# A feed-forward block spread over four macro steps, its bias row added a layer earlier, and square roots at the head of a step

## The chip, the cores and the metric

The kernel runs on one NeuronCore of one Trainium2 chip, written directly against the engines: every engine has its own instruction list, and the lists meet only at semaphores. The engines are named as in the profile: PE (matrix product) with its weight loads PEld, DVE (vector), ACT (activations), POOL (here it only issues gathers) and SP (it issues the plain DMAs). The metric is the device time of one execution in microseconds.

## The reference

A graph with 6250 nodes and 200000 edges, sorted by destination, goes through three graph-attention layers with 8 heads of 32 columns. For each edge there is a logit from its source, its destination and, in the first two layers, its 16 edge features; a softmax is taken over the edges that share a destination; the sources' rows, weighted by it, are summed by destination. Between the layers stand a relu, residual sums and layer norms. Behind the third layer each node passes a feed-forward block:

```python
out = agg.reshape(N, HEADS * HEAD_DIM) + xn @ W_res + bias
out = layer_norm(out, ln2_g, ln2_b)
ff = gelu_tanh(out @ ffn_w1 + ffn_b1) @ ffn_w2 + ffn_b2
return out + ff
...
x = _layernorm(x + _L1_gnn_ref(...))
```

with widths 256, 1024 and 256, all in float32.

## The kernel before

A setup phase sorts out indices and weights, a phase projects the input nodes, and then `edges` runs three times, as layers l = 0, 1 and 2. In each, the edges go through in 104 macro steps of 16 tiles of 128 edges (`MACROS`, `G`). `body(M)` is written once for each engine, and its order in the code is the order of that engine's instructions.

For each macro step POOL issues 16 gathers (L833), each of 128 rows of the node table in HBM, into one of three slots of `gbuf`; it may go on to step M once PE has finished the sums of step M - 3. ACT builds two one-hot matrices, `onehot` (L848, L854) for the sums of the next step and `onehot_t` (L863, L867) for the logits of the step after that, and takes the exponentials (L873 to L877). DVE adds the gathered source terms to the logits (`alpha`, L1294), runs the scans for the maxima, takes the differences (L1344), weighs the gathered rows (L1269) and adds PE's sums to the windows' accumulators (L1280).

PE's list in one step reads: two of the eight `sums`, turn the logits; two sums, move the ends; two sums, move the carries; one sum, turn the maxima; one sum, and at the end `logits` of step M + 2. Each of the moves waits for a piece of DVE's chain on step M + 1, and `logits` waits for `onehot_t`.

The destinations lie in 49 windows of 128 nodes. A window is complete about every 2.12 steps (`ready_macro`, `RANK_AFTER`). In layer 2 it then passes a front in the two steps behind (`begun`, `going`): maxima and factors, the rows and their variance, a square root (L953), the normalised rows (L959), and a transposition by PE into `o_t` (L1125, L967). Two windows make a duo. Three steps after the second one is complete comes an up step (`UP_AT`): eight column blocks of `o_t` times `w1` (L1147) in four pairs, each followed by two gelus on ACT (L978). The next step is the down step (`DOWN_AT`): for both windows a bias row through `ones1` (L1155), the scaled residual through `diag` (L1157), and eight products with `w2` (L1165). The step after that is the sum step (`SUM_AT`): `last_sums` adds `x1` and takes the variance (L1455 to L1460), `last_root` takes its square root (L984), and one step later the rows are normalised and stored. So of 4.25 steps on average one is an up step and one a down step; below, a step with none of the three is called free. ACT loads a table whenever exp, sqrt and gelu take turns (ACT_TABLE_LOAD).

Of the kernel before, what the change touches and what calls it, by code (L numbers as in the profile page):

```python
# [14 lines left out]
P = 128  # L15
# [29 lines left out]
KT = F // P  # L45
# [38 lines left out]
def build(nc, A, out):  # L84
    with ExitStack() as ctx:
# [41 lines left out]
        m["brow2"] = sb("brow2", [1, F])  # L127
# [3 lines left out]
        with ExitStack() as early:  # L131
# [3 lines left out]
            m["wx"] = [sb_early(f"wx{l}", [P, KT, ROW + H]) for l in range(3)]  # L135
            m["wres"] = sb_early("wres", [P, KT, F])
# [10 lines left out]
def setup(nc, sem, A, m, d, psum):  # L147
# [6 lines left out]
    with ExitStack() as ctx:  # L154
# [49 lines left out]
        bias1 = sb("bias1", [1, 3, F])  # L204
# [8 lines left out]
        with nc.Block() as block:  # L213
            @block.sync
            def _(sp):
# [17 lines left out]
                for i, a in enumerate(("L1_gnn_bias", "L1_gnn_ln2_b", "L1_gnn_ffn_b2")):  # L233
                    sp.dma_start(bias1[:, i, :], A[a].rearrange("(a c) -> a c", a=1)).then_inc(w_in, 16)
# [85 lines left out]
            def _(dve):  # L320
# [127 lines left out]
                ch.inc(V.tensor_tensor(m["brow"][:, ROW + H:], psum[0:1, 1, 0:F], bias1[:, 0, :], ALU.add))  # L448
                ch.inc(V.tensor_tensor(m["brow2"][:, :], bias1[:, 1, :], bias1[:, 2, :], ALU.add))
# [156 lines left out]
def edges(nc, sem, A, m, d, psum, l, out=None):  # L606
# [5 lines left out]
    link_in = [sem(f"link_in{b}" + n_) for b in range(2)]  # L612
    tab_in = [sem(f"tab_in{b}" + n_) for b in range(2)]
# [7 lines left out]
     proj_used, x1_ready, x1_out, res_mm, res_ready, res_out) = (  # L621
        sem(k + n_) for k in ("x_in", "x_used", "y_ready", "var_ready", "sd_ready", "scale_ready", "h_ready", "h_tr",
                              "h_t_ready", "proj", "row_ready", "row_out", "proj_used", "x1_ready", "x1_out",
                              "res_mm", "res_ready", "res_out"))
    (own_in, own_used, res_in, res_used, x1_in, dm_ready, f_ready, on_ready, o_tr, o_t_ready, o_t_used, up, gelu,
     down, sum_ready, var2_ready, sd2_ready, scale2_ready, out_ready, stored, w_in, fb_mm, fold_ready) = (
        sem(k + n_) for k in ("own_in", "own_used", "res_in", "res_used", "x1_in", "dm_ready", "f_ready", "on_ready",
# [16 lines left out]
    with ExitStack() as ctx:  # L644
# [43 lines left out]
        if l == 2:  # L688
# [15 lines left out]
            o_t = sb("o_t", [P, KT, 2 * P])  # L704
# [28 lines left out]
        with nc.Block() as block:  # L733
            @block.sync
            def _(sp):
# [31 lines left out]
                def store_nodes(i):  # L767
                    n = node_window(ENG.SP, i)
                    if l == 1:
                        sp.wait_ge(x1_ready, i + 1)  # L770
                        sp.dma_start(node_rows(d["x1"], n), x1[:, :]).then_inc(x1_out, 16)
# [15 lines left out]
                def load_duo(k):  # L787
                    if k >= 1:
                        sp.wait_ge(sum_ready, 2 * k)
                    for i in duo_ranks(k):  # L790
                        sp.dma_start(x1[:, i % 2, :], node_rows(d["x1"], node_window(ENG.SP, i))).then_inc(x1_in, 16)
# [7 lines left out]
                for M in range(MACROS + 10):  # L799
# [39 lines left out]
            def _(act):  # L839
# [122 lines left out]
                def front_turned(i):  # L962
                    act.wait_ge(o_tr, i + 1)
                    if i >= 2 and i % 2 == 0:
                        act.wait_ge(o_t_used, i // 2)
                    half = i % 2 * P
                    X.activation(o_t[:, :, half:half + P], psO.rearrange("p (k n) -> p k n", k=KT), ACT.Copy  # L967
                                 ).then_inc(o_t_ready, 1)

                def gelus(k, q):  # L970
                    n = len(duo_ranks(k)) * P
                    if k == 0 and q == 0:
                        act.wait_ge(fold_ready, 1)
                    if q == 0 and k >= 1:
                        act.wait_ge(down, 2 * k)
                    for c in (2 * q, 2 * q + 1):
                        act.wait_ge(up, FT * k + c + 1)
                        X.activation(g[:, c, 0:n], psum[:, pair_bank[c % 2], 0:n], ACT.Gelu_apprx_tanh,  # L978
# [609 lines left out]
```

## Time and profile before

| | us |
|---|---|
| median of 3 runs | 6778.78 (6774.16 to 6780.94) |
| profiled execution, device time | 6780.28 |
| its span, first to last instruction | 6778.6 |

The page gives the busy time of each engine. A view of stretches gives the same for any part of the span, with the clock granted to PE as a share of the full one; a view of lines gives, for each group of equal instructions, its busy time, the mean of one, and the idle time of its engine just before it with what ended it. Idle time before a gather that is put down to "issue" is the engine's own.

### The profile page before, as it was taken

The numbers are of one execution on the slowest core, as the hardware profiler recorded it, in microseconds if no ns is written. First come the engines' busy times: TensorE is split into PE (matmuls) and PEld (weight loads), VectorE is DVE, ScalarE is ACT, GpSimd is POOL, SyncE is SP. The second block draws the span as 40 slices with busy tenths as digits, with TensorE's granted clock in tenths as the row PEclk, the third lists the DMA queues.
The fourth block names the chain that finished last, engine by engine and source line by source line (L and its number), as shares of the span: only waits on it lengthen the run. The fifth ranks groups of instructions, "written<-read, shape, count | busy, mean of one in ns | idle before, by whom it ended". The sixth has DMA issues, their size and how long they took to land. (4 is left out here: it accounts for less than half of the span.)

```text
span 6778.6 us, 133209 instructions
## 1 busy us (share of the span) xinstructions
PE 5200.4 (77%) x31697; PEld 3849.3 (57%) x31697; DVE 4344.0 (64%) x11843; ACT 4149.9 (61%) x8211; POOL 4774.5 (70%) x5033
## 2 busy tenths in 40 slices
PE   2677777777777768787878788868888888888887
PEld 1455555555555545555555555645666666666665
DVE  3266666666666656666666666656676767666665
ACT  0556555555555456666666666656676666676675
POOL 1377777777777577777777777757777777777773
PEclk7888888888888878888888888777888888888888
DMA  6455555555555455555555555545555545555553
GB/s 99 132 148 148 150 148 149 149 147 151 147 151 147 116 152 156 158 157 158 158 157 158 157 158 155 160 124 144 142 147 145 140 143 144 143 141 144 142 148 84
DMA packets 514261, 982.42 MB, mean 145 GB/s; under 512 B 133351, under 2 KB 313105, under 8 KB 513534
## 3 DMA queue, kind: packets, MB, share of 16 engines
q0 software_dynamic: 240336, 676.91, 37.2%
q1 hardware_dynamic: 273198, 296.98, 14.8%
q8 instruction: 314, 5.14, 0.3%
q14 instruction: 413, 3.38, 0.2%
HBM read 926.23 MB, written 47.15 MB: 144 GB/s over the span
## 5 line engine op out<-in xcount | busy, mean ns | idle before, releaser
L833 POOL DMA_INDIRECT gbuf_e<-htab,src_t x4992 | 4741.6, 950 | 1889.4 <-issue 1505.0
L1074 PE MATMUL psum<-gbuf_e,onehot_e 128*128 128x264 f32 (+1 forms) x9984 | 3130.8, 461 | 83.0 <-DVE gbuf_e L1269 82.2
L1074 PEld LDWEIGHTS psum<-gbuf_e,onehot_e 128*128 128x128 f32 x9984 | 2165.5, 228 | 539.3 <-issue 90.7
L1269 DVE TENSOR_TENSOR gbuf_e<-gbuf_e,psum 128x1024 f32<-128x1024 f32 x1248 | 1494.3, 1215 | 210.3 <-ACT psum L873 195.9
L848 ACT ACTIVATE onehot_e<-iota,nd_t 128x128 f32<-128x128 f32 x4992 | 1496.2, 388 | 70.8 <-PE psum L1074 70.5
L1280 DVE TENSOR_TENSOR acc<-acc,psum 128x264 f32 (+1 forms) x2496 | 1062.9, 426 | 672.0 <-PE psum L1074 598.9
L1061 PE MATMUL psum<-a_dst,onehot_t_e 128*128 x14976 | 789.9, 170 | 81.9 <-issue 53.9
L1080 PE MATMUL psum<-ident,alpha_e 128*128 128x128 f32 x312 | 125.9, 403 | 915.2 <-DVE alpha_e L1299 912.1
L1061 PEld LDWEIGHTS psum<-a_dst,onehot_t_e 128*128 128x128 bf16 x14976 | 701.1, 100 | 213.2 <-issue 110.7
L863 ACT ACTIVATE onehot_t_e<-dl_e,pidx 128x2048 bf16<-128x2048 bf16 x312 | 621.4, 1992 | 242.1 <-DMA dl_e<-nd_dram 242.1
L873 ACT ACTIVATE psum<-dif_e 128x128 f32<-128x128 f32 x312 | 87.4, 280 | 1038.4 <-DVE dif_e L1344 999.6
L1080 PEld LDWEIGHTS psum<-ident,alpha_e 128*128 128x128 f32 x312 | 52.3, 168 | 1055.5 <-DVE alpha_e L1299 1048.7
L1294 DVE TENSOR_TENSOR alpha_e<-psum,gbuf_e 128x128 f32<-128x128 f32 x312 | 116.3, 373 | 820.4 <-DMA gbuf_e<-htab,src_t 819.6
L854 ACT ACTIVATE onehot_e<-onehot_e 128x2048 f32<-128x2048 f32 x312 | 595.9, 1910 | 9.9
L867 ACT ACTIVATE onehot_t_e<-onehot_t_e 128x2048 bf16<-128x2048 bf16 x312 | 595.7, 1909 | 9.2
L921 ACT ACTIVATE row_e<-psum 128x264 f32<-128x264 f32 x98 | 38.2, 390 | 398.9 <-PE psum L1109 398.8
L1093 PE MATMUL psum<-ident,mx_e 128*128 128x128 f32 x312 | 104.9, 336 | 183.2 <-DVE mx_e L1335 182.9
L1147 PE MATMUL psum<-o_t_e,w_e 128*128 128x256 f32 (+1 forms) x800 | 232.4, 442 | 7.0 <-ACT g_e L978 6.4
L1093 PEld LDWEIGHTS psum<-ident,mx_e 128*128 128x128 f32 x312 | 44.6, 143 | 302.4 <-DVE mx_e L1335 300.8
L1057 PE MATMUL psum<-webd,ea_e 128*128 128x64 f32 x832 | 163.9, 281 | 47.0 <-DMA ea_e<-in_ea_b 28.5
L1165 PE MATMUL psum<-w_e,g_e 128*128 128x256 f32 x784 | 192.3, 390 | 0.0
L1147 PEld LDWEIGHTS psum<-o_t_e,w_e 128*128 128x128 f32 x800 | 167.9, 223 | 35.8 <-ACT g_e L978 8.2
(250 smaller groups left out, 4895.2 us busy)
## 6 DMA issues: line engine op xcount, KB each, us to landing
dl_e<-nd_dram SPq DMA_DIRECT2D x312, 512.0 KB
gbuf_e<-htab,src_t POOLq DMA_INDIRECT x4992
ea_e<-in_ea_b SPq DMA_DIRECT2D x1664, 16.0 KB
link_e<-link_dram SPq DMA_DIRECT2D x312, 64.5 KB
htab<-row_e SPq DMA_DIRECT2D x98, 132.0 KB
link_dram<-link_s SPq DMA_DIRECT2D x13, 516.0 KB, 17.4
htab<-row_n SPq DMA_DIRECT2D x25, 264.0 KB
own_row_e<-htab SPq DMA_DIRECT2D x49, 132.0 KB
```

The lines of the kernel that those rows point to most:

```text
L833: pool.indirect_dma_start(out=gbuf[:, M % SLOTS, t, 0:ROW], out_offset=None, in_=d["htab"][l], in_offset=bass.IndirectOffsetOnAxis(ap=m["s ...
L848: last = X.activation(onehot[:, M % 2, t, :], m["iota"][:, :], ACT.Abs, bias=m["nd_t"][:, at:at + 1])
L854: X.activation(onehot[:, M % 2, :, :], onehot[:, M % 2, :, :], ACT.Relu, bias=1.0, scale=-1.0).then_inc(onehot_ready, 1)
L863: n = ch.inc(X.activation(onehot_t[:, b, :, :], dl[:, :, :], ACT.Abs, bias=m["pidx"][:, 0:1]))
L867: X.activation(onehot_t[:, b, :, :], onehot_t[:, b, :, :], ACT.Relu, bias=1.0, scale=-1.0).then_inc(onehot_t_ready, 1)
L1061: last = X.matmul(psA[:, t * H:(t + 1) * H], onehot_t[:, b, t, :], a3[:, bass.ds(w[t // J], 1), q, :].rearrange("p o h -> p (o h)"), start ...
L1074: last = X.matmul(psM[:, step % banks, 0:W], onehot[:, M % 2, t + j, :], gbuf[:, M % SLOTS, t + j, :], start=j == 0, stop=j == J - 1)
L1080: X.transpose(psT, alpha[:, :], m["ident"][:, :]).then_inc(turned, 1)
L1147: last = X.matmul(psum[:, pair_bank[c % 2], 0:n], w1[:, kk, c * P:(c + 1) * P], o_t[:, kk, 0:n], start=kk == 0, stop=kk == KT - 1)
L1165: last = X.matmul(psum[:, pair_bank[b], 0:F], g[:, c, b * P:(b + 1) * P], w2[:, c, :], start=False, stop=c == FT - 1)
L1269: V.tensor_tensor(rows, rows, exP[:, t, :].unsqueeze(3).to_broadcast([P, 4, H, C]), ALU.mult).then_inc(weighted, 1)
L1280: V.tensor_tensor(acc_of(w[s]), acc_of(w[s]), psM[:, step % banks, 0:W], ALU.add).then_inc(added, 1)
```

## The change

The bias row of the second product (`ln2_b` + `ffn_b2`) is no longer a matrix product in layer 2: `brow2` holds it in all partitions, and DVE adds it to `x1` in layer 1 (`node_sum`), before `x1` is stored. The eight column blocks of a duo are spread over two up steps, four in each; its two windows over two down steps, one in each; each piece stands behind one of PE's four moves. `last_sums` takes one window a step and stands ahead of `alpha` in DVE's list. The front spreads over three steps (`begun`, `going`, `turning`), and both square roots stand at the head of ACT's step. `o_t` has two buffers. All lasts a few steps longer at the end.

```diff
-UP_AT = {ready_macro(duo_ranks(k)[-1]) + 3: k for k in range(DUOS)}
-DOWN_AT = {M + 1: k for M, k in UP_AT.items()}
-SUM_AT = {M + 2: k for M, k in UP_AT.items()}
+UP_FIRST = {}
+for k in range(DUOS):
+    UP_FIRST[k] = max(ready_macro(duo_ranks(k)[-1]) + 4, UP_FIRST[k - 1] + 4 if k else 0)
+UP_AT = {M + a: (k, a) for k, M in UP_FIRST.items() for a in range(2)}
+DOWN_AT = {UP_FIRST[i // 2] + 2 + i % 2: i for i in range(WINDOWS)}
+SUM_AT = {M + 1: i for M, i in DOWN_AT.items()}
+OUT_AT = {UP_FIRST[k] + 5: k for k in range(DUOS)}
...
-                ch.inc(V.tensor_tensor(m["brow2"][:, :], bias1[:, 1, :], bias1[:, 2, :], ALU.add))
+                ch.inc(V.tensor_tensor(m["brow2"][:, :], m["brow2"][:, :], fb2[:, :], ALU.add))
...
+                def node_sum(i):
+                    dve.wait_ge(x1_ready, i + 1)
+                    V.tensor_tensor(x1[:, :], x1[:, :], m["brow2"][:, :], ALU.add).then_inc(x1_sum, 1)
...
-                    if l == 2 and M - 2 in RANK_AFTER:
-                        load_front(RANK_AFTER[M - 2])
+                    if l == 2 and M - 3 in RANK_AFTER:
+                        load_front(RANK_AFTER[M - 3])
                     if l == 2 and M - 1 in SUM_AT:
-                        load_duo(SUM_AT[M - 1])
-                    if l == 2 and M - 4 in SUM_AT:
-                        store_duo(SUM_AT[M - 4])
+                        load_sum(SUM_AT[M - 1])
+                    if l == 2 and M - 3 in OUT_AT:
+                        store_duo(OUT_AT[M - 3])
...
                 def last_body(M):
-                    begun, going = RANK_AFTER.get(M - 1), RANK_AFTER.get(M - 2)
-                    k_up, k_sum, k_out = UP_AT.get(M), SUM_AT.get(M), SUM_AT.get(M - 1)
+                    begun, turning = RANK_AFTER.get(M - 1), RANK_AFTER.get(M - 3)
+                    k_up, up_half = UP_AT.get(M, (None, 0))
+                    k_out = OUT_AT.get(M)
                     more = M + 1 < MACROS
 
-                    def gelu_pair(q):
+                    def gelu_part(q):
                         if k_up is not None:
-                            gelus(k_up, q)
-                    if going is not None:
-                        front_normal(going)
+                            gelus(k_up, 4 * up_half + q)
+                    if turning is not None:
+                        front_root(turning)
                     if k_out is not None:
-                        last_normal(k_out)
+                        last_root(k_out)
                     if more:
                         edge_distances(M + 1, 0, G // 2)
-                    if begun is not None:
-                        front_factors(begun)
-                    gelu_pair(0)
+                    gelu_part(0)
+                    if turning is not None:
+                        front_normal(turning)
...
                     if M + 2 < MACROS:
-                        node_onehot(M + 2, lambda: gelu_pair(3))
+                        node_onehot(M + 2, lambda: gelu_part(3))
                     else:
-                        gelu_pair(3)
+                        gelu_part(3)
                     if begun is not None:
-                        front_root(begun)
-                    if k_sum is not None:
-                        last_root(k_sum)
+                        front_factors(begun)
                     if more:
                         exponentials(M + 1)
...
-                def ups(k, q):
+                def ups(k, c):
...
+                    if c < 2 and k >= 1:
+                        pe.wait_ge(sum_ready, 2 * k - 1 + c)
+                    if c >= 2:
+                        pe.wait_ge(gelu, FT * k + c - 1)
...
-                        X.matmul(psum[:, pair_bank[b], 0:F], m["ones1"][:, :], m["brow2"][:, :], start=True, stop=False)
...
-                    if k_up is not None:
-                        ups(k_up, 0)
-                    if k_down is not None:
-                        downs_begin(k_down)
+                    def products(q):
+                        if k_up is not None:
+                            ups(k_up, 4 * up_half + q)
+                        if i_down is not None:
+                            downs(i_down, q)
...
-                    if l == 2 and going is not None:
-                        node_scale(going)
+                    if turning is not None:
+                        node_scale(turning)
                     if k_out is not None:
                         last_scale(k_out)
+                    if i_sum is not None:
+                        last_sums(i_sum)
...
-                    if begun is not None and l == 2:
-                        front_rows(begun, ns[begun])
+                    if going is not None and l == 2:
+                        front_rows(going, ns[going])
...
-                    if k_sum is not None:
-                        for i in duo_ranks(k_sum):
-                            last_sums(i)
+                    if begun is not None and l == 1:
+                        node_sum(begun)
```

Two places show what moves. The first is ACT at the end of a sum step that is also a window's `begun` step; `dif_e` are the differences whose exponential starts the next step, `sd_e` the roots. Before:

```order
L854 ACTIVATE onehot_e<-onehot_e 128x2048
L863 ACTIVATE onehot_t_e<-dl_e,pidx 128x2048
L867 ACTIVATE onehot_t_e<-onehot_t_e 128x2048
L953 ACT_TABLE_LOAD
L953 ACTIVATE sd_e<-var_e 128x1
L984 ACTIVATE sd_e<-var_e 128x2
L873 ACT_TABLE_LOAD
L873 ACTIVATE psum<-dif_e 128x128
L875 ACTIVATE gbuf_e<-dif_e 128x16x8
L877 ACTIVATE rr_e<-shift_e 128x8
```

and now, at the end of a step and the head of the next (line numbers are those of the changed file):

```order
L873 ACTIVATE onehot_t_e<-onehot_t_e 128x2048
L955 ACT_TABLE_LOAD
L955 ACTIVATE f_e<-dm_e 128x16
L879 ACTIVATE psum<-dif_e 128x128
L881 ACTIVATE gbuf_e<-dif_e 128x16x8
L883 ACTIVATE rr_e<-shift_e 128x8
L989 ACT_TABLE_LOAD
L989 ACTIVATE sd_e<-var_e 128x2
L854 ACTIVATE onehot_e<-iota,nd_t 128x128 x8
L983 ACT_TABLE_LOAD
L983 ACTIVATE g_e<-psum,fb1n_e 128x256
```

The roots and their table load have gone from ahead of the exponential to behind it; gelu's load follows eight `onehot_e` rows later, and one more load stands ahead of the factors `f_e`.

The second place is PE at the head of a down step; `brow` with `ones` is the bias row, `diag_e` the residual, `gbuf_e` with `onehot_e` the sums, `w_e` with `g_e` the products. Before:

```order
L1155 MATMUL psum<-brow,ones 128x256
L1157 MATMUL psum<-diag_e,o_t_e 128x128 x2
L1155 MATMUL psum<-brow,ones 128x256
L1157 MATMUL psum<-diag_e,o_t_e 128x128 x2
L1074 MATMUL psum<-gbuf_e,onehot_e 128x272 x4
L723 TENSOR_LOAD of
L723 ISA x4
L1080 MATMUL psum<-ident,alpha_e 128x128
L1165 MATMUL psum<-w_e,g_e 128x256 x4
L1074 MATMUL psum<-gbuf_e,onehot_e 128x272 x4
L723 TENSOR_LOAD of
```

and now, from the same head on:

```order
L1080 MATMUL psum<-gbuf_e,onehot_e 128x272 x4
L730 TENSOR_LOAD of
L730 ISA x4
L1086 MATMUL psum<-ident,alpha_e 128x128
L1162 MATMUL psum<-diag_e,o_t_e 128x128 x2
L1168 MATMUL psum<-w_e,g_e 128x256 x2
L1080 MATMUL psum<-gbuf_e,onehot_e 128x272 x4
L730 TENSOR_LOAD of
L730 ISA x4
L1090 MATMUL psum<-tails_e,headsel 8x34
L1131 MATMUL psum<-ident,on_e 128x128 x2
L1168 MATMUL psum<-w_e,g_e 128x256 x2
```

The step now begins with the sums; behind each move stands a quarter of one window's products, the residual with the first, and the bias row is gone.

## Rows read from the trace of the kernel before

**Rows 1.** the page's first line and its line of busy times by engine.

```profile
span 6778.6 us, 133209 instructions
PE 5200.4 (77%) x31697; PEld 3849.3 (57%) x31697; DVE 4344.0 (64%) x11843; ACT 4149.9 (61%) x8211; POOL 4774.5 (70%) x5033
```

**Rows 2.** stretches: layer 1, layer 2, the end; columns in its first line.

```profile
core 0: us, PE busy (x) PEld busy (x) DVE busy (x) ACT busy (x) POOL busy (x), PEclk, DMA share, GB/s
2372.00:4463.00 2091.00, 1658.69 (x10155) 1200.21 (x10156) 1407.27 (x3873) 1385.16 (x2699) 1581.72 (x1664) 0.83 0.57 157
4541.00:6720.00 2179.00, 1860.01 (x10937) 1397.24 (x10938) 1506.39 (x4201) 1468.82 (x2837) 1561.40 (x1641) 0.83 0.51 142
6720.00:6779.00 59.00, 38.84 (x169) 29.77 (x168) 20.72 (x65) 19.21 (x38) 0.00 (x0) 0.88 0.06 18
```

**Rows 3.** gathers in layer 1, in 68 steps of layer 2; layer 2's waits.

```profile
L833 POOL DMA_INDIRECT gbuf_e<-htab,src_t x1664 | 1581.7, 951 | 545.6 <-issue 498.9 <-POOLq L97 37.2 <-PE psum L1074 9.4
...
L833 POOL DMA_INDIRECT gbuf_e<-htab,src_t x1090 | 1037.2, 952 | 405.9 <-issue 332.1 <-PE psum L1074 73.9
...
POOL gbuf_e L833 <- PE psum L1074: 98.3, 40, 5.5
```

**Rows 4.** up, down, sum and free step; then 68 steps (as Rows 2).

```profile
5213.20:5237.30 24.10, 22.26 (x122) 16.96 (x120) 16.07 (x48) 17.56 (x34) 18.32 (x20) 0.86 0.51 143
5237.30:5260.30 23.00, 22.59 (x126) 17.45 (x126) 12.50 (x34) 14.98 (x28) 15.98 (x17) 0.85 0.60 176
5260.30:5279.60 19.30, 15.01 (x97) 10.80 (x96) 15.55 (x47) 12.82 (x25) 12.52 (x13) 0.88 0.41 113
5279.60:5297.70 18.10, 14.12 (x94) 10.28 (x92) 15.21 (x45) 11.87 (x27) 13.63 (x15) 0.75 0.43 116
...
5041.80:6484.50 1442.70, 1236.72 (x7266) 931.61 (x7266) 998.90 (x2794) 983.13 (x1892) 1037.03 (x1090) 0.83 0.51 143
```

**Rows 5.** waits in the 68 steps: total us, times, longest us.

```profile
ACT g_e L978 <- PE psum L1147: 69.0, 66, 5.0
...
DVE alpha_e L1294 <- DMA gbuf_e<-htab,src_t: 57.1, 23, 5.4
...
PE psum L1074 <- DVE gbuf_e L1269: 40.5, 16, 3.6
```

**Rows 6.** timeline at a sum step's end: start, us, engine, line, what.

```profile
5279.64 0.28 DVE L1344 TENSOR_TENSOR dif_e<-alpha_e,psum 128x128 f32<-128x128 f32 x1
...
5280.11 0.41 DVE L1455 TENSOR_TENSOR yy_e<-psum,x_e 128x256 f32<-128x256 f32 x1
...
5282.67 0.20 ACT L984 ACTIVATE sd_e<-var_e 128x2 f32<-128x2 f32 x1 [5.13 <-DVE var_e L1460]
...
5282.90 1.28 ACT L873 ACT_TABLE_LOAD   x1
...
5284.19 0.28 ACT L873 ACTIVATE psum<-dif_e 128x128 f32<-128x128 f32 x1
```

**Rows 7.** PE groups in the 68 steps: count, busy us, mean ns, idle before.

```profile
L1147 PE MATMUL psum<-o_t_e,w_e 128*128 128x256 f32 x512 | 151.6, 448 | 0.0
...
L1165 PE MATMUL psum<-w_e,g_e 128*128 128x256 f32 x512 | 127.4, 393 | 0.0
...
L1157 PE MATMUL psum<-diag_e,o_t_e 128*128 128x128 f32 x128 | 39.1, 461 | 0.0
...
L1155 PE MATMUL psum<-brow,ones 1*128 1x256 f32 x64 | 37.5, 686 | 1.1 <-issue 0.7
```

**Rows 8.** ACT groups in the 68 steps, columns as in Rows 7.

```profile
L867 ACT ACTIVATE onehot_t_e<-onehot_t_e 128x2048 bf16<-128x2048 bf16 x68 | 129.7, 1908 | 1.6
...
L978 ACT ACTIVATE g_e<-psum,fb1n_e 128x256 f32<-128x256 f32 x128 | 58.3, 471 | 69.2 <-PE psum L1147 69.0
...
L873 ACT ACT_TABLE_LOAD x40 | 51.3, 1283 | 0.7
```

**Rows 9.** one 128x256 addition on DVE in layer 1, columns as in Rows 7.

```profile
L1368 DVE TENSOR_TENSOR y_e<-y_e,b 128x256 f32<-128x256 f32 x49 | 20.8, 425 | 1.7
```

More of the change, by code:

```diff
@@ L612, in edges @@
     link_in = [sem(f"link_in{b}" + n_) for b in range(2)]
+    x1_in = [sem(f"x1_in{b}" + n_) for b in range(2)]
     tab_in = [sem(f"tab_in{b}" + n_) for b in range(2)]
@@ L1039, in _ @@
                 else:
-                    for M in range(MACROS + 6):
+                    for M in range(MACROS + 11):
                         last_body(M)
@@ new lines, in ups, with downs @@
+                    last.then_inc(up, 1)
+                def downs(i, q):
+                    b, k = i % 2, i // 2
+                    if q == 0:
+                        if b == 0:
+                            pe.wait_ge(gelu, FT * (k + 1))
+                        for kk in range(KT):
+                            last = X.matmul(psum[:, pair_bank[b], kk * P:(kk + 1) * P],
+                                            o_t[:, k % 2, kk, b * P:(b + 1) * P], diag[:, kk, :], start=kk == 0,
+                                            stop=False)
+                        if i == duo_ranks(k)[-1]:
+                            last.then_inc(o_t_used, 1)
+                    for c in (2 * q, 2 * q + 1):
@@ L1196, in body @@
                         node_project(going)
-                    if k_up is not None:
-                        ups(k_up, 1)
-                    if k_down is not None:
-                        downs(k_down, 0, 0, FT // 2)
+                    products(0)
                     to(4)
@@ L1205, in body @@
                         move_ends(M + 1)
-                    if going is not None and l == 2:
-                        front_turn(going)
-                    if k_up is not None:
-                        ups(k_up, 2)
-                    if k_down is not None:
-                        downs(k_down, 0, FT // 2, FT)
+                    if turning is not None:
+                        front_turn(turning)
+                    products(1)
                     to(6)
@@ L1218, in body @@
                         node_turn(begun)
-                    if k_up is not None:
-                        ups(k_up, 3)
-                    if k_down is not None:
-                        downs(k_down, 1, 0, FT // 2)
+                    products(2)
                     to(7)
@@ L1229, in body @@
                         node_residual(going)
-                    if k_down is not None:
-                        downs(k_down, 1, FT // 2, FT)
+                    products(3)
                     to(8)
@@ L1250, in _ @@
                 logits(1, first_windows(1))
-                for M in range(MACROS + (2 if l < 2 else 5)):
+                for M in range(MACROS + (2 if l < 2 else 10)):
                     body(M)
```

109 lines of the change are left out of this document (48 added, 61 removed).

## The prediction

> **What bounds the kernel now.** The page's busy line comes first [rows 1]: PE is busy for 77% of the span, POOL for 70%, the others for less. That is a mean over three layers with different limits, so the next view is by stretches [rows 2] and by gathers [rows 3]. In layer 1 POOL's gathers take 1581.7 us and the gaps between them that are POOL's own ("issue") 498.9, together 2080.6 of 2091; it waited 9.4 us for PE. So layer 1 goes at POOL's pace, 20.0 us a step of 16 gathers, and no work of another engine counts there until it fills that. In layer 2 POOL waited 98.3 us for PE in 40 places. This sum is what a faster feed-forward block can give back at most while the gathers stay as they are.
>
> Take the 68 steps of layer 2 from 5041.8 to 6484.5, which hold 16 duos [rows 4]: 1442.7 us, 21.2 a step. POOL alone would need 1037.2 + 332.1 = 1369.3, which is 20.1 a step; the rest is its 73.9 us of waiting [rows 3]. The four single steps [rows 4] show where it comes from. An up step takes 24.1 and a down step 23.0 us, with PE busy for 22.3 and 22.6: full. The sum step takes 19.3 and the free one 18.1, with PE busy for 15.0 and 14.1. The two long steps put PE so far behind that POOL, with three slots, stands still; in the two short ones PE catches up, and now and then DVE waits for gathers, 57.1 us in all [rows 5]. So PE is full in two steps of four and POOL is lost to it there. Over the stretch PE has 1236.7 busy and 206.0 idle.
>
> **The change part by part**, for these 68 steps.
>
> The bias row: 64 products of one row, 37.5 us of PE [rows 7], nearly all in the full down step. They go: -37.5. In their place layer 1 gets an addition of 128x256 on DVE for each window, 49 x 0.43 = 21 us [rows 9]. DVE is busy there for 1407 of 2091 us [rows 2], POOL sets the pace, so I take 0; without that cover it would be 21. The setup's two broadcasts in place of two rows I also take at 0; the nearest thing in a row is that one addition of 0.4.
>
> The roots: at the end of a sum step the differences are there at 5279.9, yet the exponential starts at 5284.2 [rows 6], because ACT's root waits for two `last_sums` on DVE (from 5280.1 to 5282.7) and then a table is loaded, 1.28. PE pays for it at the next step's first sums: 16 waits, 40.5 us, one for each duo [rows 5]. With the roots behind the exponential this wait goes. What is late next is the weighing itself, 0 to 1 us behind the logits. I take -40.5.
>
> The `last_sums`, one window at a time, now stand ahead of `alpha`: (5282.7 - 5280.1) / 2 = 1.3 us for each of 32 windows, 42 us on DVE [rows 6]. PE does two sums before it needs `alpha`, so about half lies beside them. I take +20, between 0 and 42.
>
> The products: the same work, 151.6 for the ups, 127.4 + 39.1 for the downs [rows 7], in four steps and not in two. An up step loses half its ups, 151.6 / 32 = 4.7 us of PE, a down step one window, 166.5 / 32 = 5.2, and its bias rows, 2.3. That leaves the up step at 17.5 busy and the down step at 15.1, and the sum and free steps become up and down steps of the same size. The order shows the pieces behind PE's four moves, where it waits for DVE today. I count no gain for this overlap beyond the gather waits, which go as PE no longer runs ahead: -57.1 of idle time.
>
> New waits: in an up step the logits wait for `onehot_t`, whose last pass now stands behind the fourth gelu, and that behind the last piece of ups, which PE does after the last move. So 58.3 / 128 = 0.46 and 1.91 us [rows 8] lie between that piece and the logits, and PE has one sum to do meanwhile, a little over 1 us. I take 1.2 a step, +38 in 32 up steps; bounds 0 and 32 x 2.4 = 76.
>
> Table loads: in ACT's order the program has 285 of them, not 237, all 48 more in layer 2, and 124, not 92, in these steps. At 1283 ns [rows 8] that is +41 us of ACT's time, 0.6 a step. ACT is busy for 983.1 of 1442.7 [rows 4], 14.5 a step, and 15.1 then; most of the loads stand where ACT waits for PE anyway (69.0 us in front of gelus, rows 5). I take 0, with 41 as the other end. The Trainium skill (ScalarE: Activation LUTs, "Table sets: the hidden batching unit") advises to finish one set of functions before switching to the next, and its examples put a load at about 2.7 us; by that figure the loads would cost 86 us of ACT, while the trace has less than half of it for one. The change goes against that advice, which is the third rival's side.
>
> SP issues the same loads and stores, the front's and `x1` up to a step nearer to their use; I see no wait in it that a step of 20 us would not cover, and take 0.
>
> Sum: PE busy 1236.7 - 37.5 = 1199.2; idle 206.0 - 40.5 - 57.1 + 20 + 38 = 166.4; together 1365.6, which is 4 us under POOL's 1369. So PE would just keep pace and POOL is the bound again. With so little to spare and up steps that stay longer than the down steps, some waiting remains; I take 90% of the 73.9 as recovered. Over all of layer 2: 0.9 x 98.3 = 88.5. The end is 59 us [rows 2]. The second window of the duo before the last now falls into it, 5.2, and two loads, 2.6, against some bias rows: +3, between -5 and +12. The profiled execution is 6780.3 (span 6778.6): 6780.3 - 88.5 + 3 = 6694.8. It stood 1.5 above the median of the runs, so 6693.
>
> **The rivals.** First, POOL never waits: 98.3 back and an end as long as now, 6778.8 - 98 - 5 = 6676 with the best end. For it: the clock. PE's clock falls to its lower level, 1.2 GHz, in stretches with idle time: 0.75 of full in the free step, 0.85 to 0.86 in the full ones [rows 4], 0.83 over the stretch. At 0.86 throughout, PE's 1199 us become 1199 x 0.83 / 0.86 = 1157, and there are 42 us to spare. Against it: the sum step has 0.88 with idle time, so the rows do not order neatly. The Trainium skill (TensorE: Matmul & The Clock Gate, "Why this matters for your kernels") says that idle gaps between bursts of products bring the clock down and steady work keeps it up; by that rule this rival gains weight. 15%.
>
> Second, only the bias rows pay, and ACT's loads and the new waits eat the rest: 37.5 x 98.3 / 73.9 = 50, less 3 for the end: 6732. For it: ACT is busy for 17.6 of the up step now, and an up step that also turns a window and stores one will have three loads and two normalisations. 22%.
>
> Third, slower: ACT becomes the bound of the up steps, of which there are now two in a duo. Its list is in order, four gelus each wait for a piece of PE's, and exponential, `onehot` and `onehot_t` stand behind them. Today's four steps and a quarter are 24.1 + 23.0 + 19.3 + 18.1 + 4.5 = 89. With down steps at 19.5 and 4.5 for the quarter, two up steps break even at (89 - 39 - 4.5) / 2 = 22.8. If they stay at today's 24.1, each duo loses 2.6, 16 of them 42, all of layer 2 42 x 98.3 / 73.9 = 55: 6778.8 + 55 + 3 = 6837; from about 23.2 on the kernel is slower by more than 0.2%. Against it: half of PE's and ACT's feed-forward work has left the step. 9%.
>
> Fourth, the spread does not do what it says: the gelus come too late for PE to use the gaps, the bias rows' gain is spent there, and the time stays within 14 us. 6%.
>
> **How the numbers follow.** The forecast has 48%, the rivals 15, 22, 9 and 6. 0.2% (13.6 us) is about what a measurement of this kernel can tell from no change. Faster: 48 + 15 + 22 = 85%; same 6%; slower 9%. The range takes in the first rival with the better end and the second with the dearest loads (41 us of which most are exposed): 6665 to 6770; the fourth and third lie outside it.
>
> **What would show it.** Right: in layer 2 POOL's waits for PE under 20 us; steps of 20.1 to 20.3 us with up steps of 20 to 22; no L1155 in layer 2; the exponential within 1 us of the differences at a step that holds a `last_sums`; PE idle for 2 to 2.5 us a step. Wrong: POOL's waits still above 60 us; PE waiting more than 2.4 us for `onehot_t` in up steps; first sums waiting for the weighing in more than one step of four; a longer layer 1; an end above 70 us.

## The result, and the profile after

| kernel | median, us | runs | lowest to highest |
|---|---|---|---|
| before | 6777.62 | 4 | 6774.16 to 6780.94 |
| changed | 6710.22 | 4 | 6706.72 to 6718.78 |

The ratio is 0.9903, with a 95% interval of 0.9889 to 0.9917: 66 us less by the ratio, 67 by the medians. The profiled execution took 6710.0 us. The page's span and busy times, which answer to [rows 1]:

```profile
span 6708.3 us, 133134 instructions
PE 5098.7 (76%) x31599; PEld 3794.9 (57%) x31599; DVE 4366.7 (65%) x11892; ACT 4202.3 (63%) x8259; POOL 4775.6 (71%) x5033
```

Stretches of the changed kernel: layer 1, layer 2, the same 68 steps as in [rows 4], and the end from the last differences on.

```profile
core 0: us, PE busy (x) PEld busy (x) DVE busy (x) ACT busy (x) POOL busy (x), PEclk, DMA share, GB/s
2375.00:4466.00 2091.00, 1651.04 (x10159) 1194.01 (x10160) 1425.41 (x3921) 1386.01 (x2702) 1583.39 (x1664) 0.83 0.56 157
4543.00:6646.00 2103.00, 1751.28 (x10802) 1336.14 (x10803) 1506.47 (x4188) 1515.63 (x2878) 1558.69 (x1640) 0.88 0.52 147
...
5036.00:6423.10 1387.10, 1159.60 (x7200) 888.34 (x7200) 1000.25 (x2792) 1018.59 (x1924) 1034.95 (x1090) 0.89 0.53 149
6645.90:6708.30 62.40, 45.05 (x207) 36.60 (x205) 23.89 (x77) 24.85 (x47) 0.00 (x0) 0.94 0.09 28
```

Layer 1 takes as long as before ([rows 2]: 2091; from its first gather to layer 2's 2127.3 us before and 2128.3 now), though DVE does 49 more additions there. The 68 steps of layer 2 went from 1442.7 to 1387.1 us, 20.4 a step. PE's busy time fell by 77.1. The first experiment below has the same matrix products at a clock of 0.84 and 1193.8 us of PE; so 42.9 come with the bias rows and 34.2 with the rest of the change, in which the clock rose to 0.89 of full. How much of the 34.2 is the clock's, no run shows. But PE's idle time rose, from 206.0 to 1387.1 - 1159.6 = 227.5. The waits in the 68 steps tell where (total us, times, longest; [rows 5] for before):

```profile
PE psum L1086 <- DVE alpha_e L1295: 101.0, 52, 5.4
...
PE psum L1099 <- DVE mx_e L1331: 56.2, 36, 2.0
PE psum L1067 <- issue: 35.1, 12, 3.2
...
PE psum L1067 <- ACT onehot_t_e L873: 32.4, 20, 1.9
DVE alpha_e L1290 <- DMA gbuf_e<-htab,src_t: 26.3, 17, 4.9
...
POOL gbuf_e L839 <- PE psum L1080: 20.6, 25, 4.0
```

POOL waits for 20.6 us, not 73.9 [rows 3]. The wait of the first sums for the weighing (40.5 in rows 5) is gone from the list. In its place PE waits longer for `alpha` and, in front of the logits (L1067), for ACT: 32 waits, exactly the 32 up steps. Waits of both kinds stood in the kernel before, too:

```profile
PE psum L1080 <- DVE alpha_e L1299: 45.4, 26, 4.7
...
PE psum L1061 <- issue: 36.6, 16, 2.7
...
PE psum L1061 <- ACT onehot_t_e L867: 6.3, 16, 0.5
```

Sorted by step, 79 of the 101.0 us for `alpha` lie in the 32 steps that hold a `last_sums`, and 11 in the four other first up steps, where DVE waits for gathers; only 10 lie in the steps right behind an up step. From one set of differences to the next, up steps take 19.2 and 20.9 us on average (first and second), down steps 22.6 and 19.4. So the long step is now the first down step, behind the second up step. The timeline shows one such pair (start, us, engine, line, what, idle before). ACT at the end of a second up step:

```profile
5260.31 0.45 ACT L983 ACTIVATE g_e<-psum,fb1n_e 128x256 f32<-128x256 f32 x1
5260.66 0.36 ACT L973 ACTIVATE o_t_e<-psum 128x256 f32<-128x256 f32 x1
5260.93 1.99 ACT L869 ACTIVATE onehot_t_e<-dl_e,pidx 128x2048 bf16<-128x2048 bf16 x1
5262.82 0.46 ACT L983 ACTIVATE g_e<-psum,fb1n_e 128x256 f32<-128x256 f32 x1
5263.18 1.90 ACT L873 ACTIVATE onehot_t_e<-onehot_t_e 128x2048 bf16<-128x2048 bf16 x1
5265.10 1.28 ACT L955 ACT_TABLE_LOAD   x1
5266.39 0.22 ACT L955 ACTIVATE f_e<-dm_e 128x16 f32<-128x16 f32 x1
5266.51 0.26 ACT L879 ACTIVATE psum<-dif_e 128x128 f32<-128x128 f32 x1
```

DVE and PE in the same place:

```profile
5260.65 0.28 DVE L1340 TENSOR_TENSOR dif_e<-alpha_e,psum 128x128 f32<-128x128 f32 x1
...
5266.81 2.38 DVE L1265 TENSOR_TENSOR gbuf_e<-gbuf_e,psum 128x1024 f32<-128x1024 f32 x2 [4.18 <-ACT psum L879]
```

```profile
5260.96 1.08 PE L1080 MATMUL psum<-gbuf_e,onehot_e 128*128 128x272 f32 x4
5265.28 3.21 PE L1067 MATMUL psum<-a_dst,onehot_t_e 128*128 x48 [3.25 <-issue]
5268.49 2.15 PE L1080 MATMUL psum<-gbuf_e,onehot_e 128*128 128x272 f32 x4
```

The differences are there at 5260.9, and their exponential starts at 5266.5, because gelu, `o_t` copy, both passes of `onehot_t`, a table load and the factors stand ahead of it. PE stands still for 3.25 us, and "issue" in that row hides ACT: the logits start 0.2 us behind the end of `onehot_t` (5265.08).

### The profile page after: what moved, and what is told of

It is laid out like the page before. It is cut to its first block and busy times, and to the rows that moved or that the text cites. A ratio compares the mean times of both kernels' runs of the same rounds, so it can differ in the third digit from the quotient of the medians.

```text
span 6708.3 us, 133134 instructions
## 1 busy us (share of the span) xinstructions
PE 5098.7 (76%) x31599; PEld 3794.9 (57%) x31599; DVE 4366.7 (65%) x11892; ACT 4202.3 (63%) x8259; POOL 4775.6 (71%) x5033
## 3 DMA queue, kind: packets, MB, share of 16 engines
q0 software_dynamic: 240336, 676.91, 37.5%
## 5 line engine op out<-in xcount | busy, mean ns | idle before, releaser
L1067 PE MATMUL psum<-a_dst,onehot_t_e 128*128 x14976 | 786.1, 170 | 118.5 <-ACT onehot_t_e L873 56.6
L1067 PEld LDWEIGHTS psum<-a_dst,onehot_t_e 128*128 128x128 bf16 x14976 | 697.4, 99 | 243.4 <-issue 141.7
L1099 PE MATMUL psum<-ident,mx_e 128*128 128x128 f32 x312 | 101.0, 324 | 176.9 <-DVE mx_e L1331 176.0
L1168 PE MATMUL psum<-w_e,g_e 128*128 128x256 f32 x784 | 220.8, 409 | 0.0
L1115 PE MATMUL psum<-wx,h_t_e 128*128 128x272 f32 x392 | 184.7, 620 | 0.7 <-ACT h_t_e L911 0.7
```

The costliest lines, as they stand in the source:

```text
L1067: last = X.matmul(psA[:, t * H:(t + 1) * H], onehot_t[:, b, t, :], a3[:, bass.ds(w[t // J], 1), q, :].rearrange("p o h -> p (o h)"), start ...
L1115: last = X.matmul(psN[:, 0:ROW + H], h_t[:, k, :], m["wx"][l + 1][:, k, :], start=k == 0 and l == 0, stop=k == KT - 1)
L1168: last = X.matmul(psum[:, pair_bank[b], 0:F], g[:, c, b * P:(b + 1) * P], w2[:, c, :], start=False, stop=c == FT - 1)
```

## Experiments

Each ratio is to the kernel before, run on the same chip; "68 steps" are the same steps of layer 2 in each trace. The first batch takes the change apart.

**1. The bias row alone.** The kernel before, with this part of the change only:

```diff
-                        X.matmul(psum[:, pair_bank[b], 0:F], m["ones1"][:, :], m["brow2"][:, :], start=True, stop=False)
...
+                    if begun is not None and l == 1:
+                        node_sum(begun)
```

> The kernel before with the bias rows alone moved to layer 1; products, roots and sums stay where they were. Theory (PE full in the down steps, and POOL waits for it): 37.5 us of PE go from 68 steps, so about 50 us over layer 2 if all of it counts, 25 to 50 in the mean: 6728 to 6753, POOL's waits for PE in layer 2 at 50 to 70 us. Rival (the gain is the spread's, and the rows lay beside waits): under 10 us, 6768 or more.

Measured: 6710.35 us, ratio 0.9907 (0.9890 to 0.9923), the gain of the whole change, and more than the theory had (6728 to 6753). Its 68 steps and its waits:

```profile
5028.40:6420.40 1392.00, 1193.78 (x7201) 912.67 (x7200) 998.98 (x2793) 981.71 (x1892) 1037.31 (x1090) 0.84 0.52 148
```

```profile
PE psum L1076 <- DVE gbuf_e L1270: 39.0, 16, 3.4
PE psum L1063 <- issue: 34.9, 16, 2.7
POOL gbuf_e L835 <- PE psum L1076: 26.3, 30, 2.2
```

64 products, 37.5 us in all [rows 7], bring POOL's waits down by 47.6 in these steps, while the weighing wait stays.

**2. All but the bias row.** The changed kernel with the bias matrix product back in `downs` and `node_sum` gone.

> The changed kernel with the bias rows as PE products in layer 2 again, one at the head of each down step's products. Theory (POOL nearly bounds the changed kernel, so added PE work in the down steps is largely absorbed): 5 to 20 us slower than the changed kernel, 6715 to 6730. Rival (PE bounds every step): 37.5 x 98.3 / 73.9 = 50 us slower, 6760.

Measured: 6756.23 us, ratio 0.9978 (0.9969 to 0.9988). The spread and the roots together bring 15 us; POOL still waits 51.5 us, at a clock of 0.88. By the ratios this is 51 us slower than the changed kernel. The theory, with 5 to 20, was wrong, and the rival's 50 came: the down steps do not absorb the rows.

**3. The roots back.** The changed kernel, roots ahead of the exponential again:

```diff
-                    if turning is not None:
-                        front_root(turning)
-                    if k_out is not None:
-                        last_root(k_out)
...
+                    if RANK_AFTER.get(M - 2) is not None:
+                        front_root(RANK_AFTER[M - 2])
+                    if M + 1 in OUT_AT:
+                        last_root(OUT_AT[M + 1])
```

> The changed kernel with both square roots ahead of the exponential again, at the end of the step before. The last sums stay early, so the root no longer waits for them. Theory (it was the wait for the last sums that cost 40 us, not the root's place): within 10 us of the changed kernel, 6702 to 6720. Rival (two table loads of 1.28 ahead of the exponential cost in each of 24 duos and 49 windows): 30 us or more, 6740.

Measured: 6732.41 us, ratio 0.9943 (0.9926 to 0.9960), by the ratios 27 us slower than the changed kernel: more than the theory's 10, less than the rival's 30. The first sums wait for the weighing again, 28.0 us in 24 places, and POOL 36.5 and not 20.6. Within the spread the place of the roots is worth 1406.4 - 1387.1 = 19 us of the 68 steps.

**4. The stored rows' normalisation later.** The changed kernel with `last_normal` behind the exponentials of its step.

> The changed kernel with the output rows' normalisation, two passes of 0.58 us, moved on ACT from ahead of the third gelu to behind the exponential. Theory (what is left of POOL's waits comes from ACT's list in the second up step, where onehot_t is 3.3 us late for PE and the exponential 5.6 us behind the differences): that step is 1.1 us shorter, 10 to 25 us less in all, 6685 to 6700, POOL's waits under 20 us. Rival (PE or the alpha chain decides): within 5 us, 6705 to 6715.

Measured: 6693.26 us, ratio 0.9884 (0.9867 to 0.9900); POOL waits 11.9 us, and the longest wait in front of the logits falls from 3.2 to 2.3. The 68 steps go from 1387.1 to 1380.2 us. All this goes the theory's way, but the intervals of the two ratios overlap.

**5. The window's sum later.** The changed kernel with `last_sums` behind the tile maxima instead of ahead of `alpha`.

> The changed kernel with last_sums moved on DVE from ahead of alpha to behind the scans of the tile maxima in the same step. Theory (the 56 us that PE waits more for alpha than before, 101.0 against 45.4 in 68 steps, are last_sums' 1.3 us in 32 steps): PE's wait for alpha falls by 30 to 42 us, POOL's waits by 10 to 15, time 6690 to 6702. Rival (alpha is late because the exponential is, behind ACT's list): wait and time within 5 us of the changed kernel.

Measured: 6705.35 us, ratio 0.9891 (0.9875 to 0.9908). PE's waits for `alpha` fall from 101.0 to 84.3, by 16.7 where the theory had 30 to 42, and POOL's from 20.6 to 15.2; DVE's waits for gathers rise from 26.3 to 50.9. The intervals of the two ratios overlap.

**6. No tables to change.** The changed kernel with Identity in place of gelu and Copy in place of the square roots in layer 2. It leaves out both functions and, with them, 186 table loads.

> The changed kernel with Identity for gelu and Copy for both square roots in layer 2, which leaves out these functions and 186 table loads of 1.28 us. Theory (ACT's loads are what makes the second up step long): PE's waits for onehot_t (67 us in 68 steps) fall under 20, POOL's waits under 8, time 6675 to 6690. Rival (PE's work bounds the steps): the waits move elsewhere and the time stays within 8 us of the changed kernel's 6710.

Measured: 6685.02 us, ratio 0.9857 (0.9841 to 0.9874). ACT's busy time in the 68 steps falls by 167.2 us to 851.4, the time by 10.6, the end from 62.4 to 52.9. PE's waits in front of the logits do not move:

```profile
PE psum L1067 <- issue: 35.1, 12, 3.2
PE psum L1067 <- ACT onehot_t_e L873: 32.4, 20, 1.9
```

The theory had them under 20: it was wrong. The table loads are not what these waits come from; in the pair shown above, none stands between the last product (5261.1) and the second pass of `onehot_t`. Other work in ACT's list counts: experiment 4, which moves the normalisation of the stored rows, took the row of 35.1 to 27.2.

**7. Half of the up products.** The changed kernel with only one of the two halves (`kk`) of each product; the other half is left out.

> The changed kernel with the first half of the contraction alone in each block of ups, which leaves out 256 of PE's 512 products there, some 73 us in 68 steps; ACT's list is as before. Theory (ACT bounds the second up step): PE waits longer for onehot_t, the time falls by under 12 us, 6698 or more. Rival (PE bounds): POOL's waits go under 8 us, time 6675 to 6690.

Measured: 6697.61 us, ratio 0.9875 (0.9858 to 0.9891). PE's busy time falls by 40.5 us in the 68 steps, the time by 10.7; the waits in front of the logits stay (42.8 and 28.9). A microsecond of PE's work in the up steps was worth about a quarter of one. By the ratios the program takes 19 us less, between the theory (under 12) and the rival (20 to 35).

**8. Experiments 4 and 5 together.**

> The changed kernel with the output rows' normalisation behind the exponential and last_sums behind the scans of the tile maxima. Theory: the two gains add until POOL is the only bound, POOL's waits in layer 2 at 5 to 15 us, 6680 to 6692. Rival (they are the same gain): as the late normalisation alone, 6693.

Measured: 6694.87 us, ratio 0.9876 (0.9860 to 0.9893); the 68 steps take 1375.7 us, POOL waits 10.2. The ratio cannot be told from that of experiment 4 (0.9884), so the runs do not show that the two gains add.

**9. No spread at all.** Experiment 1 with the roots at the head of the next step, and the two normalisations behind the first gelus:

```diff
                     if going is not None:
-                        front_normal(going)
+                        front_root(going)
                     if k_out is not None:
-                        last_normal(k_out)
+                        last_root(k_out)
...
-                    if begun is not None:
-                        front_root(begun)
-                    if k_sum is not None:
-                        last_root(k_sum)
```

> The kernel of the first experiment (before, with the bias row added in layer 1), and the two square roots at the head of the next step instead of ahead of the exponential; the products are not spread. Theory A (the spread is not needed; what counts is PE's work and the wait of the first sums for the weighing): PE's 39 us of that wait go, POOL's waiting in the 68 steps falls from 26 to under 10 us, the 68 steps take about 1375 us, the program about 6690 us, level with or below the whole change. Rival B (without the spread the up and down steps stay full and POOL keeps losing there): the wait for the weighing goes, but POOL still waits 20 to 30 us and the program stays at 6705 to 6715. Rival C (the roots stand in the way at the head, since DVE's scale waits for them ahead of alpha): slower than the first experiment, above 6720.

Measured: 6674.27 us, ratio 0.9852 (0.9835 to 0.9868). It beats both kernels, and theory A's 6690. Its 68 steps and waits:

```profile
5027.10:6395.00 1367.90, 1183.39 (x7201) 900.65 (x7200) 996.70 (x2794) 998.65 (x1905) 1035.49 (x1088) 0.86 0.52 151
```

```profile
DVE alpha_e L1295 <- DMA gbuf_e<-htab,src_t: 121.3, 43, 5.9
...
PE psum L1076 <- DVE gbuf_e L1270: 25.1, 16, 2.2
POOL gbuf_e L835 <- PE psum L1076: 6.7, 22, 0.3
```

POOL never stands still for longer than 0.3 us, and DVE waits 121.3 us for gathers: the layer goes at POOL's pace, with up and down steps as full as they were but for the bias rows.

**10. The last pass of `onehot_t` ahead of the fourth gelu**, on top of experiment 8:

```diff
-                        node_onehot(M + 2, lambda: gelu_part(3))
-                    else:
-                        gelu_part(3)
+                        node_onehot(M + 2)
+                    gelu_part(3)
```

> The eighth experiment (last_normal behind the exponentials, last_sums behind the tile maxima), and the last pass of onehot_t ahead of an up step's fourth gelu, not behind it. Theory A (the logits wait in up steps because that pass stands behind the gelu, as the prediction said): PE's waits in front of L1067 (67 us in the changed kernel) fall to under 45, POOL's waiting from 10 to about 5 us, the program by 0 to 6 us, to 6688 to 6695. Rival B (ACT's whole list is late in up steps, wherever the pass stands): the waits stay above 60 and the time does not change; PE would then wait as long, with the same work behind it.

Measured: 6680.27 us, ratio 0.9863 (0.9847 to 0.9879); the 68 steps take 1368.7 us, POOL waits 7.5; the interval of the ratio overlaps that of experiment 8. The waits in front of the logits:

```profile
PE psum L1066 <- issue: 24.6, 12, 2.1
PE psum L1066 <- ACT onehot_t_e L873: 8.2, 8, 1.7
```

From 56.2 in experiment 8 to 32.8: the gelu accounts for nearly half. The 12 that stay are all in second up steps that also turn a window, where ACT has the copy of `o_t` besides: half theory A, half rival B. With these three moves the spread too reaches POOL's pace.

**11. The roots alone.** The edit of experiment 9 on the kernel before; the bias rows stay.

> The kernel before with nothing but the two square roots moved to the head of the next step; bias rows and full up and down steps stay. Theory A (parts pay by what they take out of PE's list, up to POOL's floor): the first sums' 40.5 us of waiting for the weighing fall to about 25, as in the ninth experiment, POOL's 74 us in the 68 steps to 45 to 55, the program by 25 to 40 us, to 6735 to 6750. Rival B (the roots pay only where the down step is no longer full): the wait is handed on to the next one, POOL waits 65 us or more, the program stays above 6765.

Measured: 6708.11 us, ratio 0.9906 (0.9890 to 0.9923), more than theory A had. Its 68 steps and waits:

```profile
5025.90:6412.80 1386.90, 1228.97 (x7265) 926.49 (x7264) 998.46 (x2794) 999.42 (x1905) 1033.04 (x1088) 0.84 0.52 149
```

```profile
POOL gbuf_e L833 <- PE psum L1074: 27.2, 29, 2.6
PE psum L1074 <- DVE gbuf_e L1269: 24.0, 16, 2.0
PE psum L1061 <- ACT onehot_t_e L867: 6.3, 16, 0.5
PE psum L1061 <- issue: 0.3, 1, 0.3
```

The weighing wait falls by only 16.5 us, as expected; the rest is in the last row, which stood at 36.6 us in 16 places before. The timeline of the kernel before shows what that is. In the step behind [rows 6] ACT waits 3.10 us for DVE's scale, with the normalisation of a front (L959) at the head of its list, and everything behind it comes late: `onehot_t` ends at 5300.2.

```profile
5287.91 0.60 ACT L959 ACTIVATE on_e<-o_e,nmr_e,rstd_e 128x256 f32<-128x256 f32 x1 [3.10 <-DVE nmr_e L1378]
...
5298.30 1.91 ACT L867 ACTIVATE onehot_t_e<-onehot_t_e 128x2048 bf16<-128x2048 bf16 x1
```

```profile
5300.42 3.41 PE L1061 MATMUL psum<-a_dst,onehot_t_e 128*128 x48 [2.47 <-issue]
```

It looks as if one late root were paid twice: at the first sums and, some 15 us later, at the logits of the same step. But of the 16 waits only 12 stand behind a sum step's late root. The other four stand in sum steps that turn a window, and there the exponential was on time (5345.94, 0.03 us behind the differences); ACT waits 4.87 us at the same normalisation:

```profile
5351.43 0.60 ACT L959 ACTIVATE on_e<-o_e,nmr_e,rstd_e 128x256 f32<-128x256 f32 x1 [4.87 <-DVE nmr_e L1378]
...
5360.85 1.91 ACT L867 ACTIVATE onehot_t_e<-onehot_t_e 128x2048 bf16<-128x2048 bf16 x1
```

```profile
5362.97 3.31 PE L1061 MATMUL psum<-a_dst,onehot_t_e 128*128 x48 [2.15 <-issue]
```

And the four steps that follow a late root but turn no window have no wait in front of their logits. So all 16 waits stand in steps with this normalisation at the head of ACT's list (though not every such step has the wait), and the same edit moves it behind the first gelus; what the late root adds in the 12 is not shown. "The roots" of this experiment, and of experiment 9, are the roots and the normalisations together.

**12. The spread alone.** Experiment 2 with the roots back ahead of the exponential, as in experiment 3.

> The changed kernel with the bias rows back in layer 2 and the roots ahead of the exponential: only the products, last_sums and the front are spread. Theory A (the spread by itself gives PE clock and takes as much back as waits for alpha and for onehot_t): no change, 6770 to 6795, POOL's waiting in the 68 steps 65 to 80 us, PE's clock 0.87 to 0.88, PE idle above 220 us. Rival B (the spread does pay without the bias change, by ending the full up and down steps): POOL's waiting under 55 us, the program at 6735 to 6760.

Measured: 6798.05 us, ratio 1.0044 (1.0028 to 1.0061): slower than before, and by more than theory A had (6770 to 6795). Its 68 steps and waits:

```profile
5039.40:6492.00 1452.60, 1215.33 (x7266) 915.84 (x7266) 999.55 (x2794) 1018.71 (x1924) 1035.26 (x1089) 0.86 0.50 142
```

```profile
PE psum L1084 <- DVE alpha_e L1294: 84.8, 48, 3.6
POOL gbuf_e L837 <- PE psum L1078: 79.0, 42, 6.5
...
PE psum L1065 <- issue: 35.0, 12, 3.2
PE psum L1065 <- ACT onehot_t_e L871: 31.4, 20, 1.9
```

With the same products as before PE is busy for 21.4 us less, at a clock of 0.86 where it was 0.83, but idle for 237.3 us and not 206.0; POOL waits more than before. Rival B falls.

The three parts make eight kernels, all of which were timed. The table has their ratios to the kernel before. (Under the spread the normalisations stand behind the first gelu even without the roots, so in the first two rows the columns differ by that, too.)

| | no spread | spread |
|---|---|---|
| neither | 1 | 1.0044 |
| bias row | 0.9907 | 0.9943 |
| roots | 0.9906 | 0.9978 |
| both | 0.9852 | 0.9903 |

The time from the end of the differences to the start of their exponential, worked out from the traces for the 68 steps (mean us, with the number of such steps), tells what the parts do to ACT:

| kernel | up | down | sum | free | sum of all |
|---|---|---|---|---|---|
| before | 2.8 (16) | 0.03 (16) | 4.4 (16) | 1.4 (20) | 144 |
| roots alone | 1.7 (16) | 0.03 (16) | 0.2 (16) | 0.8 (20) | 47 |
| spread alone | 5.5 and 5.2 (32) | 0.03 (32) | | 1.8 (4) | 179 |
| changed | 3.9 and 4.9 (32) | 0.03 (32) | | 0.4 (4) | 142 |
| experiment 10 | 3.0 and 4.1 (32) | 0.03 (32) | | 0.2 (4) | 115 |

(Under the spread the sums fall into down, up and free steps.) With the roots at the head the exponential behind the sums is on time in the old layout (0.2 us and not 4.4). Under the spread that of the up steps is not, with or without them: each up step has gelus and `onehot_t` behind late products, and there are twice as many. The step behind pays for it: from experiment 3 to the changed kernel the exponential of the first up steps comes 1.6 us earlier (5.42 and 3.86 us late), and the second up steps, which follow, take 1.6 us less (22.44 and 20.85).

In the table of ratios, in each row the right-hand kernel is the slower one, by 0.4 to 0.7%, and beyond the intervals. The spread, as it stands in the change, takes away a third of what the other two parts give.

## Why the prediction was right, and where it was not

**The bound: right.** The forecast rested on POOL's waits for PE in layer 2 as the only thing to be had, and on POOL's own pace as the floor. The span fell by 70.3 us, the waits in layer 2 from 98.3 to 28.5, by 69.8. The two fastest kernels reach 1367.9 and 1368.7 us in the 68 steps; the floor was put at 1369.3. By their ratios they take 6677 and 6685 us on the chip of the result, near the first rival's 6676, reached by other means than the clock that was named for it.

**The share that comes back: too high.** 90% was taken; 53.3 of 73.9 us in the 68 steps came back, 72%. This is the distance from 6693 to 6710, and it comes from the terms below, whose errors partly cancel. That the total came so near is in part luck: without the spread the other two parts give 100 us of the program (experiment 9), and the spread takes 35 of them back.

**The bias rows, -37.5: too small.** Alone they took 42.9 us from PE's busy time, 50.7 from the 68 steps and 63 from the program; the second rival had 50 for the program. Its statement that only they pay was wrong all the same, since the roots pay as much. The clock, up by 0.01, would account for part of the 5.4 us beyond the rows; that was not tried by itself.

**The roots, -40.5: too small, and half of the mechanism was missing.** The forecast saw the wait for the weighing and let all of it go. Of it 16.5 us went in experiment 11 (in the changed kernel all), but 36.3 us went in front of the logits, on a row of "issue" that had not been asked for its cause. That half goes with the normalisation at the head of ACT's list: in four of the 16 places no late root stands ahead of it. PE's idle time fell by 206.0 - 157.9 = 48.1.

**The products, spread: the step that failed.** The forecast let 57.1 us of PE's idle time go and charged 20 + 38 for the new waits, about nothing in sum. The 57.1 us are a wait of DVE, not of PE: PE's own wait for `alpha`, which stands behind it, was 45.4 us in all, so 57.1 could not go. It grew by 55.6 instead, and the gather waits kept 26.3. The runs say a loss for the program of 24 to 49 us (the differences of the ratios in the table's rows, by 6778). The charge for `onehot_t` was 1.2 us in each of 32 up steps; it measured 67.5 us, 2.1 each, still under the bound of 76. That for `last_sums` holds: moving them took 16.7 us out of PE's waits for `alpha`, within 0 to 42, though only 8.3 out of its idle time, since other waits grew.

What makes the spread lose is, as far as the runs show, ACT's list in the up steps, where `onehot_t` and the exponential come late. With the roots at the head, the spread puts 67 us of waits in front of the logits where 6 to 7 stood, and loses 35 and 49 us; without, it adds 24 and 27 us to the 41 to 43 that stood there, and loses 30 and 24. Taking one gelu out of the way (experiment 10) took 23.4 us off these waits and 7.0 off the 68 steps. The exponential, in all 32 up steps 3.9 to 4.9 us late on average (the table under experiment 12), makes the weighing late, but not, in the main, `alpha`: only 10 of PE's 101.0 us there lie in the steps behind up steps. How the loss divides between `onehot_t`, the exponential and the `alpha` waits of the steps with `last_sums` is not shown. ACT's order in the up steps is the third rival's mechanism, at a place that it did not name: the up steps themselves (19.2 and 20.9 us) stay under its 22.8, and the first down step pays, with 22.6.

**The signs named ahead.** A step took 20.4 us, where 20.1 to 20.3 were named, and up steps stayed at or under 20 to 22. Three signs failed, the last in part: POOL's 28.5 us are over 20, PE's 3.3 us of idle time a step (227.5 / 68) over 2.5, and of the 32 steps that hold a `last_sums` the exponential is within 1 us of the differences in the 16 second down steps and the 4 free ones, but in none of the 12 that are first up steps. The longest wait for `onehot_t`, 3.2 us, is beyond the 2.4 that was to tell against the forecast.

**The clock: left out of the sum.** It rose from 0.83 to 0.89, a mean between the two levels of 1.2 and 2.4 GHz, while PE took 34 us less for the same products than in experiment 1. The Trainium skill (TensorE: Matmul & The Clock Gate, "Why this matters for your kernels") has steady work keep the clock up, and the trace agrees in part: the clock rose where the work was spread, but PE's idle time rose as well. It bought no time by itself: experiment 12 has a higher clock than before and is slower, and experiment 9 is faster than the changed kernel at 0.86.

**Table loads at 0: nearly.** Without any change of tables, the 124 loads of the 68 steps and the difference of the functions were worth 10.6 us there and 9.5 at the end, so by this measure the 32 loads that were added cost at most 10.6 in these steps. The advice in the Trainium skill (ScalarE: Activation LUTs, "Table sets: the hidden batching unit") is borne out in its direction: 167 us less on ACT in these steps went with 31 less for the program by the ratios, and the end, which has no gathers beside it, got nearly as much of that as 68 steps. A load took 1283 ns again. The forecast's 285 and 237 loads of the whole program are 383 and 335 in the traces; the 48 between them, and the 124 and 92 in the 68 steps, were right.

**Layer 1 and the end: right.** The additions cost nothing that shows; the end went from 58.8 to 62.4 us, where +3 was forecast.

**What stays open.** What the square roots are worth without the normalisations, which were moved with them in every run without the spread; why a microsecond taken out of the down step's matrix rows is worth more than one of POOL's wait, and why 12 of the second up steps still wait about 2 us in experiment 10, though no gelu stands between the two passes of `onehot_t` any more.

## What to carry to other kernels

Where an engine's list is in order, an instruction that waits at its head delays all that stands behind it: here a normalisation that waited 3 to 5 us for its scale was paid for some 10 us later by another engine, at the logits, and the payment stood under "issue". Ask such a row for its cause before the sum is made, and ask whose idle time a wait is before it is taken off. Evening out the work of a full engine is no gain by itself; here the spread pieces brought waits into twice as many up steps, and the even kernel was the slower one. Before a change with several parts is kept as one, time the parts: two of these three, a few lines each, give half as much again as the whole.

## What was not expected of the hardware

PE's granted clock rose where its work was spread, though PE stood idle for longer: over the 68 steps (means between the levels of 1.2 and 2.4 GHz) it was 0.83 with 206.0 us idle before, 0.86 with 237.3 under the spread alone, and 0.89 with 227.5 in the changed kernel. With the bias rows or the roots alone it was 0.84. It rose without the spread, too: in experiment 9, with both, to 0.86 with 184.5 us idle. So neither the spread nor the idle time alone orders these figures.
